# One search reduction over two PSUM banks in an attention kernel, and a score ring of two banks

## The edit

The two matmuls of a key pair now write two neighbouring banks, and one VectorE instruction reads both (1,024 columns) and writes the negated maximum straight into negm. The buffer hm, the joining reduction and its semaphore go. The search takes four banks, as two pairs, and a search matmul that opens a pair waits for the reduction of the pair two before; the signal to VectorE comes with the second matmul of a pair. The score ring has two banks where it had three. Second-image projections use other banks, with a wait added where two of them share one. The hidden layer at the end keeps a ring of three.

```diff
--- before.py
+++ after.py
@@ -70,9 +70,11 @@
                for i, n in enumerate(FIRST_SHARES)) + tuple((u, 0, QT, UNIT * u) for u in range(1, NUNITS))
 
 
-SC, MXB, ACC, MISC = 0, 3, 6, 7
-ROT = 3
-FIRST_BANKS = (SC, SC + 1, SC + 2, ACC)
+SC, MXB, ACC, MISC = 0, 2, 6, 7
+ROT = 2
+HID_ROT = 3
+FIRST_BANKS = (SC, SC + 1, ACC, MXB + 3)
+SECOND_BANKS = (SC, SC + 1, ACC, SC)
 
 
 FIRST_MEANS = -5
@@ -97,7 +99,7 @@
 
 
 LATE = HG * (ALL - LEAD)
-LATE_RING = (SC, SC + 1, SC + 2, MXB + 1, MXB + 2, MXB)
+LATE_RING = (SC, SC + 1, MXB, MXB + 1, MXB + 2, MXB + 3)
 SCORE_BANKS = [SC + i % ROT for i in range(LATE)] + [
     LATE_RING[(LATE % ROT + n) % len(LATE_RING)] for n in range(HG * LEAD)]
 
@@ -107,7 +109,7 @@
     before = [n for n in range(i) if SCORE_BANKS[n] == SCORE_BANKS[i]]
     if before:
         return before[-1], None
-    searched = [m for m in range(HG * ALL) if MXB + m % ROT == SCORE_BANKS[i]]
+    searched = [m for m in range(HG * ALL // 2) if SCORE_BANKS[i] - MXB - 2 * (m % 2) in (0, 1)]
     return None, searched[-1] if searched else None
 
 
@@ -129,7 +131,7 @@
         (SLOTS + 3, 2, 0, 3), (SLOTS + 4, 0, 0, 0))
 LAST_SHARES = (slice(0, HALF // 2), slice(HALF // 2, HALF))
 
-Y_BANKS = (MXB, MXB + 1, MXB + 2, ACC, MXB)
+Y_BANKS = (MXB + 1, MXB + 2, MXB + 3, ACC, MXB + 1)
 
 
 REDO_NORM, REDO_COEF, REDO_TURN, REDO_COPY, REDO_HALF = range(5)
@@ -229,7 +231,6 @@
         den_rows = sb("den_rows", [P, QT * P])
         on = [sb(f"on{i}", [P, HALF]) for i in range(HALVES)]
         MR = HG * QT
-        hm = [sb(f"hm{i}", [P, HG, QT, HALVES]) for i in range(2)]
         negm = [sb(f"negm{i}", [P, MR]) for i in range(2)]
         mts = sb("mts", [MR, P])
         mparts = sb("mparts", [MR, PARTS, P], BF16)
@@ -314,7 +315,7 @@
         qk_more = sem("qk_more")
         q_in = [[[sem(f"q_in{b}{i}{g}") for g in range(UNITS)] for i in range(HALVES)] for b in range(OWN)]
         misc_ready, misc_out = sem("misc_ready"), sem("misc_out")
-        mx_ready, max_done, negm_ready = sem("mx_ready"), sem("max_done"), sem("negm_ready")
+        mx_ready, max_done = sem("mx_ready"), sem("max_done")
         mparts_ready = sem("mparts_ready")
         mrow_in = [sem(f"mrow_in{i}") for i in range(2)]
         st_ready, exp_done, pv_done, acc_out = sem("st_ready"), sem("exp_done"), sem("pv_done"), sem("acc_out")
@@ -568,12 +569,15 @@
                     which, half = PIECES[i]
                     pe.wait_ge(xn_ready, 1)
                     pe.wait_ge(first_rest, i + 1)
-                    pe.matmul(ps[0:C, FIRST_BANKS[i], :], wqk_sb[:, which, :], xn[:, 1, half * HALF:(half + 1) * HALF],
+                    if i == 3:
+
+                        pe.wait_ge(second_out, 1)
+                    pe.matmul(ps[0:C, SECOND_BANKS[i], :], wqk_sb[:, which, :], xn[:, 1, half * HALF:(half + 1) * HALF],
                               start=True, stop=True).then_inc(second_mm, 1)
 
                 def max_(m):
                     rows = HG * MAXIMA[m][2]
-                    pe.wait_ge(negm_ready, m + 1)
+                    pe.wait_ge(max_done, HG * steps_end(m) // 2)
                     turn("max", m)
                     pe.transpose(ps[0:rows, MISC, 0:P], negm[m % 2][:, 0:rows], identity[:]).then_inc(misc_ready, 1)
 
@@ -701,17 +705,22 @@
                     u, tile, tiles, first = MAXIMA[share(t)]
                     b, half, g = unit(u)
                     h, qt, kh = search_place(t, i)
-                    m = HG * t + i
+                    pair = (HG * t + i) // 2
                     if t % UNIT == 0 and i == 0:
                         pe.wait_ge(k_in[b][g], 16)
                         pe.wait_ge(q_in[b][half][g], 16)
+                    if t == 0 and i == 2:
+
+                        pe.wait_ge(first_rest, len(PIECES))
                     if t == 1 and i == 0:
 
                         pe.wait_ge(qk_more, 32)
-                    wait(pe, max_done, m - ROT + 1)
-                    pe.matmul(ps[:, MXB + m % ROT, :], Qs[0:PAIRS, b, half, g, h, qt * P:(qt + 1) * P],
-                              Ks[0:PAIRS, b, g, h, kh * HALF:(kh + 1) * HALF],
-                              start=True, stop=True).then_inc(mx_ready, 1)
+                    if kh == 0:
+                        wait(pe, max_done, pair - 1)
+                    mm = pe.matmul(ps[:, MXB + 2 * (pair % 2) + kh, :], Qs[0:PAIRS, b, half, g, h, qt * P:(qt + 1) * P],
+                                   Ks[0:PAIRS, b, g, h, kh * HALF:(kh + 1) * HALF], start=True, stop=True)
+                    if kh == HALVES - 1:
+                        mm.then_inc(mx_ready, 1)
 
                 def prob_v(a, part):
 
@@ -794,8 +803,8 @@
                         half, blk = divmod(i, BLK)
                         if i < HALVES:
                             pe.wait_ge(first_spread_out, i + 1)
-                        wait(pe, hid_out, i - ROT + 1)
-                        pe.matmul(ps[:, SC + i % ROT, :], w1_sb[:, blk * P:(blk + 1) * P],
+                        wait(pe, hid_out, i - HID_ROT + 1)
+                        pe.matmul(ps[:, SC + i % HID_ROT, :], w1_sb[:, blk * P:(blk + 1) * P],
                                   xn[:, 1, half * HALF:(half + 1) * HALF], start=True, stop=True).then_inc(hid_ready, 1)
                     do_jobs(SLOTS + 5)
                     for blk in range(BLK):
@@ -878,7 +887,7 @@
 
                     act.wait_ge(first_parts, len(POOL_PIECES))
                     act.wait_ge(first_parts_v, len(DVE_PIECES))
-                    nc.scalar.copy(qkf[:, which, half * HALF:(half + 1) * HALF], ps[0:C, FIRST_BANKS[i], :]).then_inc(
+                    nc.scalar.copy(qkf[:, which, half * HALF:(half + 1) * HALF], ps[0:C, SECOND_BANKS[i], :]).then_inc(
                         second_out, 1)
 
                 def max_(m):
@@ -969,7 +978,7 @@
                     def relu(i):
                         half, blk = divmod(i, BLK)
                         act.wait_ge(hid_ready, i + 1)
-                        nc.scalar.activation(hdn[1][:, blk, half * HALF:(half + 1) * HALF], ps[:, SC + i % ROT, :],
+                        nc.scalar.activation(hdn[1][:, blk, half * HALF:(half + 1) * HALF], ps[:, SC + i % HID_ROT, :],
                                              ACT.Relu, bias=b1_sb[:, blk:blk + 1]).then_inc(hid_out, 1)
 
                     for i in range(BLK * HALVES):
@@ -1224,21 +1233,17 @@
                 for slot in range(SLOTS + 1):
                     if slot < ALL:
                         m = share(slot)
-                        u, tile, tiles, _ = MAXIMA[m]
-                        for i in range(HG):
-                            n = HG * slot + i
-                            h, qt, kh = search_place(slot, i)
+                        _, tile, tiles, first = MAXIMA[m]
+                        for i in range(0, HG, HALVES):
+                            n = (HG * slot + i) // 2
+                            h, qt, _ = search_place(slot, i)
+                            at = h * tiles + qt - tile
                             dve.wait_ge(mx_ready, n + 1)
-                            nc.vector.tensor_reduce(hm[u % 2][:, h, qt, kh:kh + 1], ps[:, MXB + n % ROT, :],
-                                                    AX.X, ALU.max).then_inc(max_done, 1)
-                        if slot + 1 == steps_end(m):
-                            dve.wait_ge(max_done, HG * (slot + 1))
-                            if m >= 2:
+                            if m >= 2 and slot == first and i == 0:
 
                                 dve.wait_ge(misc_ready, number["max", m - 2] + 1)
-                            nc.vector.tensor_reduce(
-                                negm[m % 2][:, 0:HG * tiles].rearrange("p (h t) -> p h t", h=HG),
-                                hm[u % 2][:, :, tile:tile + tiles, :], AX.X, ALU.max, negate=True).then_inc(negm_ready, 1)
+                            nc.vector.tensor_reduce(negm[m % 2][:, at:at + 1], ps[:, MXB + 2 * (n % 2):MXB + 2 * (n % 2) + 2, :].rearrange("p k n -> p (k n)"),
+                                                    AX.X, ALU.max, negate=True).then_inc(max_done, 1)
                     do_jobs(slot)
                     for hh in range(OWN * HALVES - 1):
                         if slot == acc_slot(hh) + 3:
```

## The program it belongs to

```python
def conv_attention(x):                      # on group-normalised x
    qkv = einsum('bnc,oc->bno', xt, w_qkv)  # -> q, k, v: (b, 8 heads, 1024, 12)
    attn = softmax(einsum('bhnd,bhmd->bhnm', q, k) * SCALE)
    out = einsum('bhnm,bhmd->bhnd', attn, v)
    return einsum('bnc,oc->bno', out, w_proj) + b_proj

x = x + conv_attention(_gn(x))
x = x + mixture(_gn(x))   # gate (top 2 of 4 experts), hidden layer with relu, output layer
```

## The kernel as it stood

| what | value |
|---|---|
| median of 3 runs | 313.26 us (311.86 to 315.6) |
| profiled execution, span of the slowest core | 311.0 us (cores 303.7 to 311.0 us) |
| TensorE busy, whole span | 266.2 us (86%) |
| VectorE busy, whole span | 209.0 us (67%) |
| ScalarE busy, whole span | 162.9 us (52%) |
| search reductions, 128x512 each | 256, 160.3 us, mean 682 ns |
| exponentials, 128x512 each | 256, 135.4 us, mean 599 ns |
| 120 to 150 us: TensorE, VectorE busy; granted clock | 15.73, 11.51 us of 30; 0.69 |
| 150 to 180 us | 30.00, 26.25 us of 30; 1.00 |
| 180 to 210 us | 30.00, 26.08 us of 30; 1.00 |
| 210 to 240 us | 30.00, 27.33 us of 30; 1.00 |
| 240 to 260 us | 19.60, 11.66 us of 20; 1.00 |

### Profiler output for the unedited kernel

One profiled execution on the slowest core, in us unless ns is written; L12 is line 12 of the kernel. 1 busy time (PEld: TensorE's weight loads), 2 busy tenths in 40 slices (PEclk: granted clock), 3 DMA queues, 4 the chain that ended last, 5 costly groups with the idle time before them and its releaser, 6 DMA issues.

```text
span 311.0 us, 4332 instructions; the slowest of 8 cores (303.7 to 311.0 us)
## 1 busy us (share of the span) xinstructions
PE 266.2 (86%) x1583; PEld 100.2 (32%) x1586; DVE 209.0 (67%) x427; ACT 162.9 (52%) x317; POOL 56.0 (18%) x83
## 2 busy tenths in 40 slices
PE   7692959998799960079999999999999999999993
PEld 2241415554333310012332322322323243235552
DVE  4661676798698860038979899879899725443754
ACT  2252215444357750037857777757767677753450
POOL 9620012383092010000210100120112030000300
PEclk9796695999799996559999999999999999998998
DMA  6235220011011141500100000100000100000102
GB/s 146 48 89 160 99 101 3 28 58 71 3 36 58 80 141 70 203 28 4 37 3 1 0 2 4 36 4 0 0 3 5 36 4 0 0 2 0 51 0 61
DMA packets 8315, 13.00 MB, mean 42 GB/s; under 512 B 3215, under 2 KB 5135, under 8 KB 7963
## 3 DMA queue, kind: packets, MB, share of 16 engines
q1 hardware_dynamic: 8287, 12.65, 13.3%
HBM read 9.30 MB, written 3.19 MB: 40 GB/s over the span
## 4 chain that ended last, share of the span: by engine, by line
PE 63%; DMA 20%; SPq 8%; DVE 3%; POOL 2%; issue 1%; ACT 1%; POOLq 0%
PE ps L737 17%; PE ps L694 16%; PE ps L712 14%; DMA Qs<-mparts 8%; DMA k_scratch<-parts_all 7%; SPq L360 5%; PE ps L652 4%; DMA Qs<-q_scratch 3%; PE ps L546 2%; PE ps L798 2%; PE ps L618 2%; SPq L390 2%; DVE xn L1072 1%; DMA q_scratch<-parts_all 1%; PE ps L629 1%
## 5 line engine op out<-in xcount | busy, mean ns | idle before, releaser
L1232 DVE TENSOR_REDUCE hm<-ps 128x1 f32<-128x512 f32 x256 | 160.3, 682 | 57.0 <-PE ps L712 56.8
L949 ACT ACTIVATE probs<-ps 128x512 f32<-128x512 f32 x256 | 135.4, 599 | 80.9 <-PE ps L694 80.9
L694 PE MATMUL ps<-Qs,Ks 111*128 111x512 bf16 (+1 forms) x352 | 96.9, 333 | 25.6 <-DMA Qs<-mparts 25.4
L712 PE MATMUL ps<-Ks,Qs 108*128 108x512 bf16 x256 | 99.0, 400 | 8.7 <-DMA Qs<-q_scratch 5.7
L737 PE MATMUL ps<-probs,V 128*32 128x512 f32 (+1 forms) x704 | 73.4, 499 | 0.0
L694 PEld LDWEIGHTS ps<-Qs,Ks 111*128 111x128 bf16 x352 | 31.4, 102 | 91.0 <-ACT probs L949 39.3
L1353 POOL TENSOR_TENSOR mparts<-mts,ones 16x128 bf16<-16x128 f32 (+1 forms) x22 | 8.6, 390 | 175.3 <-ACT mts L888 167.7
L712 PEld LDWEIGHTS ps<-Ks,Qs 108*128 108x128 bf16 x256 | 25.2, 101 | 43.5 <-DVE hm L1232 22.5
L737 PEld LDWEIGHTS ps<-probs,V 128*32 128x32 f32 x704 | 14.7, 110 | 29.4 <-ACT probs L949 23.6
L546 PE MATMUL ps<-warm 128*128 128x512 bf16 x48 | 14.1, 426 | 1.9 <-DVE tables L1297 1.6
L1122 DVE TENSOR_SCALAR parts_all<-ps,b_sb 128x512 f32<-128x512 f32 x6 | 4.5, 751 | 9.8 <-PE ps L618 9.8
(11 more groups left out here) (119 smaller groups left out, 167.0 us busy)
## 6 DMA issues: line engine op xcount, KB each, us to landing
Qs<-q_scratch SPq DMA_DIRECT2D x7, 432.0 KB
Ks<-k_scratch SPq DMA_DIRECT2D x3, 864.0 KB
q_scratch<-parts_all SPq DMA_DIRECT2D x24, 48.0 KB
Ks<-k_scratch SPq DMA_DIRECT2D x2, 432.0 KB
k_scratch<-parts_all SPq DMA_DIRECT2D x3, 288.0 KB, 15.0
X<-in_x SPq DMA_DIRECT2D x4, 192.0 KB, 3.5
den<-r_scratch SPq DMA_DIRECT2D x3, 256.0 KB
out<-res SPq DMA_DIRECT2D x3, 192.0 KB, 2.1
```

The source lines that it names most:

```text
L694: mm = pe.matmul(ps[:, bank, n * queries:(n + 1) * queries], Ks[0:ROWS, b, g, j, kt * P:(kt + 1) * P], Qs[0:ROWS, b, half, g, j, tile * P: ...
L712: pe.matmul(ps[:, MXB + m % ROT, :], Qs[0:PAIRS, b, half, g, h, qt * P:(qt + 1) * P], Ks[0:PAIRS, b, g, h, kh * HALF:(kh + 1) * HALF], sta ...
L949: nc.scalar.activation(probs[:, a % 2, j, :], ps[:, SCORE_BANKS[HG * a + j], :], ACT.Exp, scale=SCALE).then_inc(exp_done, 1)
L1232: nc.vector.tensor_reduce(hm[u % 2][:, h, qt, kh:kh + 1], ps[:, MXB + n % ROT, :], AX.X, ALU.max).then_inc(max_done, 1)
```

## On the chip

New time over old: 1.042, so slower.

The changed kernel takes 326.31 us (325.53 to 329.48, 4 runs), the kernel before beside it 313.04 us (311.86 to 315.6, 4 runs): ratio 1.042, 95% interval 1.034 to 1.049. It is slower by 13.3 us.

The account below looks back on a forecast made before the run. TensorE was taken to bound the kernel from 137 to about 244 us. 35 slots at 0.5 us more give 18 us, with about 1 us lost and 1 us won elsewhere: 313.3 + 18 = 331 us, range 322 to 336.

Parts of the forecast that it names:

- VectorE's saving buys nothing: From 137 us to about 244 us: TensorE is busy without a gap, VectorE has slack, so its saving gains nothing there.
- The prediction's way to a gain: Early stretches: waits hidden by earlier pair reductions, VectorE's saving of 11 us pays, giving 308 us; chance of faster 0.04.
- The length of the pair reduction: Search slots: one VectorE reduction of 1,024 columns should take 0.68 + 0.62 - 0.09, about 1.21 us.
- From the end of the reduction to the next matmul: Search slots: release takes 0.12 us and weight load to matmul 0.11 to 0.15 us, entered as 0.25 us.
- the hand-over: Fourth search matmul to next slot's third: 0.42 + 1.21 + 0.25 = 1.88 us, where it was 1.31 us.
- The score ring gives nearly as much, and the two don't add: Search slots: third score waits for second exp, 193.20 where it was 192.82; this wait and the pair's run side by side.
- The number of slots: From 137 to 244 us: 37 slots, first two at the low clock losing nothing, so 35 x 0.5 = 18 us.
- Before and after the stretch: Before 137 us slower slots are swallowed but for about 1 us; early VectorE-paced stretches win about 1 us; afterwards no search.

## Afterwards

### Why the prediction was right, and which terms were too large

**The main cause.** The kernel is slower by 13.3 us because TensorE, which set the time throughout the search, now waits in nearly every slot for a PSUM bank, from about 137 us, when the second image's keys are there, to the end of the search 37 slots later. Two waits do it, side by side. The third search matmul of a slot waits for the pair reduction that started after the last search matmul of the slot before: it comes 1.71 us after that matmul, where it came 1.31 us after it. The second and third score wait for exps, since the score ring has two banks. The slot goes from 2.85 to 3.25 us, and the 37 slots of that stretch from 109.75 to 123.37 us in the profiled cores. With the changed kernel's exps and reductions both cut to half their columns in that stretch the slot was 2.90 us and the time 314.3 us, against 312.4 us of the kernel before beside it and 326.3 us of the changed kernel; that shows the cause. It isn't the load of the two engines: from 180 to 210 us VectorE was busy 26.08 us before and 22.75 after, ScalarE 21.42 and 20.67.

**VectorE's saving buys nothing: right.** The prediction said that TensorE bounds that stretch and VectorE has slack. 256 reductions of 682 ns became 128 of 1,218 ns, and VectorE's idle time before them grew from 57.0 to 82.3 us. The Trainium skill, page "Perfetto Trace Analysis", section "Optimizing Scalar/DVE Operations", says that larger operations help if the engine is saturated, and that breaking instructions up can let work finish sooner where the engine isn't saturated but makes others wait. The traces agree with the second: VectorE was not saturated and the larger operation made TensorE wait. The first no run here shows. With the reduction split again by bank, over four single banks, the slot was 3.11 us instead of 3.25 with the same score ring, and the time 323.3 us. The prediction's way to a gain, that the waits stay hidden and the saving pays (308 us), fell with these waits.

**The length of the pair reduction: right.** The prediction added to the mean of 0.68 us for 512 columns the distance of 0.62 us at which they follow each other, less 0.09 us, and came to 1.21 us; measured was 1.218 us. No row gave the 0.09 us. The second 512 columns cost 1.218 - 0.682 = 0.54 us, and 0.62 - 0.09 = 0.53 comes close to it. The fixed part of an instruction, as an estimate, is about 0.15 us here (2 x 0.682 - 1.218), so doubling the instruction nearly doubles how long a bank is held. The Trainium skill, page "VectorE: DVE Perf Modes", section "The perf-mode tier table (the rule you actually need)", lists `tensor_reduce` from PSUM at the single rate (1x) only. A time that grows by 0.54 us for 512 further columns doesn't contradict it, and no run here has the reduction at another rate.

**From the end of the reduction to the next matmul: the step that was mis-sized.** The prediction took 0.12 us for the release and 0.11 to 0.15 us from weight load to matmul, 0.25 us in all, and so 1.88 us for the hand-over. Measured were 0.06 us (reduction end 198.08 + 1.22 = 199.30, weight load 199.36) and 0.01 us (matmul 199.37), and 1.71 us for the hand-over. The 0.15 us between load and matmul in the trace of the kernel before (192.89 to 193.04) was no latency: the matmul stood behind the one before it, which had begun 0.22 us earlier (192.82, last line below). The same trace has the case in which TensorE had really waited for a reduction, and there the gap is 0.00 us (181.60):

```profile
181.60 0.10 PEld L712 LDWEIGHTS ps<-Ks,Qs 108*128 108x128 bf16 x1 [0.46 <-DVE hm L1232]
181.60 0.39 PE L712 MATMUL ps<-Ks,Qs 108*128 108x512 bf16 x1
...
192.82 0.38 PE L694 MATMUL ps<-Qs,Ks 111*128 111x512 bf16 x1
```

And the 0.12 us came from dividing a merged row of four overlapping reductions by four (192.15 + 2.48 / 4 = 192.77); with the mean length of 0.68 us the first ends at 192.83, 0.06 us before the weight load. This makes 0.40 us a slot instead of the 0.57 that the prediction's terms add up to. Its sum took 0.5, the lower end of its 0.5 to 0.57, for which it gave no reason; that took back part of the error by luck, as 35 slots at 0.57 would have given 333 us.

**The score ring gives nearly as much, and the two don't add: right, but both too large.** The prediction put the third score 0.38 us later by the score ring alone (193.20 instead of 192.82). With the score ring of two and the search back on four single banks the slot was 3.11 us, 0.26 us more than before (323.3 us in all), and it was 3.11 us again with the pair kept and the reduction cut to half its columns (321.6 us). With the exps cut to half instead, so that the search wait decides, it was 3.25 us, 0.40 more (326.1 us); with both waits at full length 3.25 us. A count of waits would have summed them to 0.66. The forecast took 0.23 us from the end of the second exp to the third score matmul. In the changed kernel that exp ends at about 198.99 (first start 197.87, 0.52 us to the next, 0.60 us long: an estimate from the merged row of four) and the matmul starts at 199.01. That the second score waits too, by 0.20 us (0.42 us after the search matmul ahead of it, where the usual distance is 0.22), wasn't foreseen; it changes nothing, since the second exp decides when the third score may start.

**The number of slots: right by luck.** The prediction counted 37 slots and took off the first two, which it said run at the low clock and lose nothing: 35. Measured are 37 slots of which 35 lose, but it is the last two that lose nothing. On the mean of the eight cores the first slot went from 3.73 to 4.31 us, and the 34 after it from 100.06 to 113.19 us, 0.39 us each. The last two took 5.94 us before and 5.86 after: there VectorE's own other work (a reciprocal, the normalisation of an image half) delayed the reductions in the kernel before, and a search matmul and, at 246.37, a score into a bank of the search waited for them. Only the first slot ran in part at the low clock: 0.55 was granted from 136 to 139 us in the kernel before, and 1.00 from there on.

**Before and after the stretch: right in the main.** The prediction said that TensorE idles behind the transfer of the second image's keys, so that slower slots ahead of it are swallowed but for 1 us, and that early stretches paced by VectorE win 1 us. The transfer takes 22.72 us before and 22.86 after, and the stage after it began 0.9 us later on the mean of all cores. A loss or gain of 1 us there can't be told from the spread of cores, 131.2 to 139.0 us.

The forecast loss was 18 us (17.5 before rounding) and the measured one is 13.3 us. The slots account for most of the difference: 35 x 0.5 = 17.5 us were forecast for them and 13.6 us measured, and that is the time from the end of a reduction to the next matmul, the step that was mis-sized.

### What to carry to other kernels

Where TensorE sets the time, a wider instruction on the engine that empties its banks is paid for in how long the banks are held: work out the time from the last matmul of a tile to the next matmul into the same banks, and compare it with the time that TensorE's order leaves between the two (here 0.42 us to the start of the reduction, 1.22 us of reduction, 0.06 us to the weight load and 0.01 us to the matmul, 1.71 us in all against 1.31 us). Bank rings compete for eight banks, so list every ring that gets smaller, and compute its wait too. A gap between a weight load and its matmul may be the matmul's place in the queue: take it from a row where TensorE had waited. Waits in parallel on the same stretch of TensorE's order don't add: taking away one shows only the next (here 0.14 of the 0.40 us came back without the pair wait, and nothing with shorter exps).

### What was not expected of the hardware

With exps cut from 512 to 256 columns (599 to 384 ns) the second and third score still waited for them, at 0.05 us a slot. Half the columns took 0.64 of the time on ScalarE here. Two scores into the same bank were 0.91 us apart in that kernel (197.26 and 198.17), where the order on TensorE brought the corresponding two 0.88 us apart in the kernel before (191.94 and 192.82). So a ring of two leaves a wait that a ring of three had hidden, even with the shorter exps.
